# Second sample's chain and router a chunk later, down products in pairs, weighted sum in four visits

**Trace summary.** The page is one execution under the profiler, slowest core; times in us unless marked ns, Lnnn a source line. Parts: engine busy times, 40 slices in busy tenths (PEclk is TensorE's granted clock), DMA queues, the critical chain, the costliest instruction groups (busy, mean ns, idle before and its releaser), DMA issues.

```text
span 148.7 us, 3206 instructions; the slowest of 8 cores (147.8 to 148.7 us)
## 1 busy us (share of the span) xinstructions
PE 129.9 (87%) x1186; PEld 79.5 (53%) x1186; DVE 97.6 (66%) x205; ACT 80.0 (54%) x155; POOL 80.6 (54%) x132
## 2 busy tenths in 40 slices
PE   7877994789999899989998998999979799997880
PEld 2232632444554455445633442589779587885770
DVE  6189993997888978896991254334757617436652
ACT  0313916599788677768777677633257313451102
POOL 8802847979765649884568533045763410906011
PEclk9999999999999999999999999999999999999998
DMA  4793247310144640000330000267600027970002
GB/s 75 194 336 109 73 135 169 126 53 23 43 133 117 153 111 4 4 4 0 57 110 4 0 4 0 70 182 188 140 0 4 4 74 184 207 177 4 0 0 71
DMA packets 9760, 12.44 MB, mean 84 GB/s; under 512 B 1824, under 2 KB 6368, under 8 KB 9736
## 3 DMA queue, kind: packets, MB, share of 16 engines
q1 hardware_dynamic: 8160, 10.67, 27.5%
q10 hardware_dynamic: 1584, 1.56, 3.8%
HBM read 8.75 MB, written 0.59 MB: 63 GB/s over the span
## 4 chain that ended last, share of the span: by engine, by line
PE 48%; ACT 11%; DVE 11%; issue 7%; POOL 3%; POOLq 1%; DVEq 0%; ACTq 0%
PE psO L984 13%; PE psR L971 8%; ACT probs L743 7%; PE psO L1042 4%; PE psA L797 3%; PE psA L799 3%; PE psA L798 3%; PE psR L803 3%; PE psA L941 3%; PE psA L934 2%; PE psR L1042 2%; PE psR L808 2%; DVE a L439 1%; DVE sh L1299 1%; DVE marked L1258 1%
## 5 line engine op out<-in xcount | busy, mean ns | idle before, releaser
L743 ACT ACTIVATE probs<-psR 128x512 f32<-128x512 f32 x80 | 42.8, 602 | 13.6 <-PE psR L971 13.6
L567 POOL TENSOR_SCALAR_AFFINE_SELECT probs<-probs 128x512 f32<-128x512 f32 (+1 forms) x40 | 21.8, 547 | 18.8 <-ACT probs L743 15.5
L971 PE MATMUL psR<-qs,ks 64*128 64x384 bf16 (+3 forms) x128 | 22.3, 301 | 2.8 <-ACT probs L743 1.7
L1115 DVE TENSOR_REDUCE mx<-psA 128x2 f32<-128x1024 f32 x16 | 19.5, 1221 | 4.5 <-PE psA L941 4.4
L765 ACT ACTIVATE silus<-psA 128x512 f32<-128x512 f32 x18 | 10.7, 598 | 21.5 <-PE psA L799 21.5
L934 PE MATMUL psA<-ks,qs 64*128 64x128 bf16 (+3 forms) x128 | 20.3, 298 | 1.9 <-DVE ks L1103 0.9
L984 PE MATMUL psO<-probs,v 128*18 128x512 f32 (+3 forms) x256 | 21.7, 437 | 0.1
L941 PE MATMUL psA<-bits 64*128 64x128 bf16 (+1 forms) x256 | 18.3, 202 | 0.0
L971 PEld LDWEIGHTS psR<-qs,ks 64*128 64x128 bf16 x128 | 6.8, 94 | 18.1 <-ACT probs L743 10.2
L941 PEld LDWEIGHTS psA<-bits 64*128 64x128 bf16 x256 | 14.0, 94 | 4.1
L1118 DVE TENSOR_REDUCE mx<-psA 128x2 f32<-128x768 f32 x16 | 15.2, 949 | 0.0
(11 more groups left out here) (167 smaller groups left out, 250.0 us busy)
## 6 DMA issues: line engine op xcount, KB each, us to landing
raw<-in_w SPq DMA_DIRECT2D x2, 576.0 KB, 7.5
qs<-parts SPq DMA_DIRECT2D x12, 96.0 KB, 2.2
ks<-bounce_c SPq DMA_DIRECT2D x2, 512.0 KB, 8.8
probs<-bounce_c SPq DMA_DIRECT2D x2, 512.0 KB, 8.8
ks<-parts SPq DMA_DIRECT2D x9, 96.0 KB, 2.2
w2c<-in_w SPq DMA_DIRECT2D x1, 576.0 KB, 5.4
xb<-in_x SPq DMA_DIRECT2D x1, 512.0 KB, 4.3
qs<-bounce_c SPq DMA_DIRECT2D x4, 128.0 KB, 3.2
```

What stands on the lines that cost most here:

```text
L567: nc.gpsimd.affine_select(out=at, in_=at, compare_op=ALU.is_ge, fill=0.0, base=0, pattern=pattern, channel_multiplier=-1).then_inc(causal_ ...
L743: nc.scalar.activation(probs[:, j % 2, 2 * u + half, :], ring_bank("b", 2 * s + half)[:, :], ACT.Exp, scale=SCALE).then_inc(ring_freed_act, 1)
L971: last = nc.tensor.matmul(bank[:, at:at + T - P * kt], ks[b][rows, pair, P * kt:P * kt + P], qs[b][rows, pair, P * kt:T], start=True, stop ...
L1115: last = nc.vector.tensor_reduce(maxima[:, :, u // 2, 3], slot, AX_X, ALU.max)
```

**Starting point.**

| | before |
|---|---|
| median of 3 runs | 150.75 us (150.55 to 150.9) |
| the profiled execution's own time | 150.44 us |
| its span, slowest core (all: 147.8 to 148.7) | 148.7 us |
| mean granted TensorE clock, by core | 0.992 to 1.000 |
| busy: PE | 129.9 us (87%) |
| busy: DVE | 97.6 us (66%) |
| busy: POOL | 80.6 us (54%) |
| busy: ACT | 80.0 us (54%) |
| chain that ended last | PE 48%; ACT 11%; DVE 11%; issue 7%; POOL 3% |

**Task.**

```python
# attention: 16 heads of 8, causal, rotary q and k
scores = einsum("bhqd,bhkd->bhqk", rope(q), rope(k)) * 8 ** -0.5
o = einsum("bhqk,bhkd->bhqd", softmax(where(causal, scores, -inf)), v) @ Wproj + bproj
x = layernorm(x + o)
# router: softmax over 16 experts, best 2 of 4 groups by their largest score, best 4 experts of those
c = chosen_scores(softmax(x @ gate_w.T))            # zero where not chosen
# 16 experts with 64 hidden values, and one shared expert with 128
y = einsum("tei,eid,te->td", silu(x @ w1) * (x @ w3), w2, c)
z = (silu(x @ ws1) * (x @ ws3)) @ ws2
out = layernorm(x + y + z)
```

**Modification.** Of the second sample's items, `ta` moves behind the down products of its chunk, `td` goes from chunk 5 (behind the down product) to chunk 6 (ahead of it), `te` and the router's VectorE work from chunk 6 to 7, `ct` from chunk 8 (ahead of the down product) to 9 (behind it). The GpSimd root of the second sample's first norm stands at chunk 5 in place of 4, and the last VectorE step of the first sample's second norm at 11 in place of 12. The weightings and down products stand at other chunks, several of them in pairs. In attention, parts 1 and 2 of each group's weighted sum, which stood at one step, stand at one step each. The other edits of the tables keep their values.

```diff
--- before.py
+++ after.py
@@ -69,18 +69,18 @@
 def item_table():
     at = {}
     for j in range(NQ):
-        at[UNITS * j - 3 if j else -5] = [("m", j)]
+        at[UNITS * j + {6: -3, 7: -3}.get(j, -3) if j else -5] = [("m", j)]
     for k in range(NQ // 2 - 1):
-        at.setdefault(2 * UNITS * k + UNITS + 9, []).append(("ta", k))
-    for step, one in ((26, ("tb", 0)), (28, ("tc", 0)), (33, ("td", 0)), (35, ("te", 0)), (39, ("ct", 0))):
+        at.setdefault(2 * UNITS * k + UNITS + (9, 9, 9)[k], []).append(("ta", k))
+    for step, one in ((26, ('tb', 0)), (28, ('tc', 0)), (33, ('td', 0)), (35, ('te', 0)), (39, ('ct', 0))):
         at.setdefault(step, []).append(one)
     return at
 
 
 ITEM_AT_STEP = item_table()
 
-ITEM_BETWEEN = {2: [("ta", 3)], 3: [("tb", 1)], 6: [("te", 1)], 8: [("ct", 1)]}
-ITEM_AFTER = {3: [("tc", 1)], 5: [("td", 1)], 11: [("y1", 1), ("y1", 2), ("y1", 3)]}
+ITEM_BETWEEN = {3: [('tb', 1)], 6: [('td', 1)], 7: [('te', 1)]}
+ITEM_AFTER = {2: [('ta', 3)], 3: [('tc', 1)], 9: [('ct', 1)], 11: [('y1', 1), ('y1', 2), ('y1', 3)]}
 
 
 def items_of_chunk(n):
@@ -88,10 +88,8 @@
 
 
 HIDDEN_AT_STEP = {37: 0, 39: 1}
-WEIGHT_AT = {2: [1], 3: [2], 4: [3], 5: [4, 5], 6: [6], 7: [7], 8: [8], 13: [10], 15: [11], 16: [12],
-             18: [13, 14, 15, 16, 17]}
-DOWN_AT = {2: [0], 3: [1], 4: [2], 5: [3], 6: [4, 5], 7: [6], 8: [7], 9: [8], 12: [9], 14: [10], 16: [11], 17: [12],
-           18: [13, 14]}
+WEIGHT_AT = {3: [1, 2, 3], 6: [4, 5], 7: [6], 9: [7], 10: [8], 13: [10], 14: [11, 12, 13], 16: [14, 15, 16], 18: [17]}
+DOWN_AT = {3: [0, 1], 5: [2, 3], 6: [4], 7: [5], 8: [6], 9: [7], 10: [8], 14: [9, 10], 15: [11, 12], 18: [13, 14]}
 TAIL = (15, 16, 17)
 LAST_CHUNK = max(*DOWN_AT, *WEIGHT_AT)
 RING = 3
@@ -131,7 +129,7 @@
 
 
 PARTS_OF_SUM = (0, 1, 3, 2)
-WEIGH_AT = {0: (0,), 2: (1, 2), 3: (3,)}
+WEIGH_AT = {0: (0,), 1: (1,), 2: (2,), 3: (3,)}
 CAUSAL_FOR_PART = (3, 4, 4, 5)
 
 
@@ -164,20 +162,9 @@
 SPLIT_AT = {-3: (0, 0), -2: (1, 0), -1: (0, 1), 0: (1, 1), 1: (0, 2), 2: (1, 2)}
 ROUND_AT = {-2: (0, 0), -1: (1, 0), 0: (0, 1), 1: (1, 1)}
 COPY_V_AT = -2
-SIDE_AT_STEP = {
-    28: [("norm1", 0, 0, 2)],
-    30: [("norm1", 0, 2, 3)],
-    36: [("start", 0, 0, 4), ("groups", 0, 0, 5)],
-    37: [("experts", 0, 0, 4)],
-}
-SIDE_AT_CHUNK = {
-    3: [("norm1", 1, 0, 2)],
-    4: [("norm1", 1, 2, 3)],
-    6: [("start", 1, 0, 4), ("groups", 1, 0, 5), ("experts", 1, 0, 4)],
-    10: [("norm2", 0, 0, 3)],
-    12: [("norm2", 0, 3, 4)],
-}
-ROOT_AT_STEP, ROOT_AT_CHUNK = {29: (0, 0)}, {4: (1, 0), 10: (2, 1)}
+SIDE_AT_STEP = {28: [('norm1', 0, 0, 2)], 30: [('norm1', 0, 2, 3)], 36: [('start', 0, 0, 4), ('groups', 0, 0, 5)], 37: [('experts', 0, 0, 4)]}
+SIDE_AT_CHUNK = {3: [('norm1', 1, 0, 2)], 4: [('norm1', 1, 2, 3)], 7: [('start', 1, 0, 4), ('groups', 1, 0, 5), ('experts', 1, 0, 4)], 10: [('norm2', 0, 0, 3)], 11: [('norm2', 0, 3, 4)]}
+ROOT_AT_STEP, ROOT_AT_CHUNK = {29: (0, 0)}, {5: (1, 0), 10: (2, 1)}
 
 
 class Chain:
```

**Forecast.** TensorE was taken to set the time in the expert chunks, with the weights' broadcast limiting the gain. 150.75 us less 3.3 us for an earlier tail, with zero for attention, gave 147.4 us, range 146.3 to 149.3.

**Effect.** New time over old: 0.9883, so faster.

| | before | after |
|---|---|---|
| median | 150.82 us (150.55 to 150.9, 4 runs) | 149.06 us (148.71 to 149.38, 4 runs) |
| profiled execution's own time; span of the slowest core | 150.44; 148.7 us | 148.77; 147.0 us |
| spans of the eight cores | 147.8 to 148.7 us | 143.9 to 147.0 us |
| mean granted clock by core | 0.992 to 1.000 | 0.987 to 1.000 |

The ratio is 0.9883, 95% interval 0.9854 to 0.9911: 1.2% faster, where 2.2% was forecast (147.4 us, range 146.3 to 149.3). The chances of the forecast call a change under 2% the same, so what came out is the outcome that had been given 0.05.

What follows compares the result with a forecast made beforehand.

Steps and rivals of the forecast that it cites:

- the outcome that had been given 0.05: Whole kernel: time the same, meaning a change under 2%, chance 0.05; faster had 0.86 and slower 0.09.
- The stalls of 1.16, 1.04, 0.87 and 0.56 us go: Expert chunks: TensorE's idle stretches before the x1 transposes and down products of chunks 7, 11, 13, mostly removed; 3.63 us in all.
- the router's wait is covered when the down product of chunk 7 moves: Chunk 7: moving its down product behind chunk 9's up products covers the 1.04 us wait caused by late router weights.
- The router came 1 us later: Second sample's router: about a chunk later in TensorE's order, but only about 1 us later in time.
- The broadcast of the weights limits the end, 1 us later, at 134.6 us: End of chunks: the last part of the broadcast weights limits the gain, landing at 134.6 us against 133.6 before.
- two GpSimd products of 1.29 us each: After the last broadcast part: two GpSimd products follow, to 137.2 us, before the tail can start.
- The forecast's gain of 3.3 us in the chunks: Expert chunks: the tail can start some 3.3 us earlier, the whole gain counted.
- 139.5 and 137.2 us: Before the tail: when chunk 13's down product waited before the change, and when the two GpSimd products were expected to end.
- In the attention steps nothing waits for the masks, and I count zero: Attention: the weighted sum's second part comes one step earlier, nothing waits there for masks today, effect zero.
- The rival named, a wait for the causal mask in each group, 5.1 us in all: Attention: second part waits up to 0.64 us for its mask in eight groups, making 152.5 us; slower had chance 0.09.

**Why the prediction was right in the chunks and wrong about attention.**

The change made the kernel faster, 150.82 to 149.06 us, a ratio of 0.9883 (0.9854 to 0.9911). The main cause is that TensorE's waits in the expert chunks went: on the slowest core its idle time there fell from 3.79 to 0.56 us, and the time from the third chunk to the tail fell from 44.9 to 41.2 us (median of eight cores). The second cause took back almost half. At the end of attention TensorE idled 1.50 us (0.69 before), 1.03 us of them for the first sample's router (0.22 before), and behind that wait its granted clock fell from 2.4 to 1.2 GHz on five of the eight cores, so that the third chunk began 1.55 us later than before on the slowest core. The metric is the slowest core: the three cores whose clock held took 143.9 to 144.5 us, the five others 145.6 to 147.0. With the old three visits put back in the changed kernel the time was 147.94 us (ratio 0.9842) and no core's clock fell there; with the four visits alone, in the kernel before, it was 152.33 us, a loss of 1.1% (ratio 1.0106, interval 1.0038 to 1.0174).

From the slowest core before (span 148.7 us) to the slowest after (147.0 us); `m` is TensorE's small product of the row maxima, one for each of the eight groups of attention, and the tail is the last down products, of chunks 15 to 17:

| stretch | before | after | difference |
|---|---|---|---|
| start to the first item `m` | 25.47 us | 25.32 us | -0.15 |
| first to second `m` | 8.44 | 8.44 | 0 |
| second to eighth `m` (six groups) | 44.98 | 44.07 | -0.91 |
| eighth `m` to the first chunk | 9.17 | 9.40 | +0.23 |
| first chunk to the turned router weights | 3.28 | 4.11 | +0.83 |
| turned weights to the third chunk | 4.54 | 6.09 | +1.55 |
| third chunk to the tail | 45.53 | 41.63 | -3.90 |
| tail to the end | 7.29 | 7.94 | +0.65 |

**The stalls of 1.16, 1.04, 0.87 and 0.56 us go: right.** The forecast had them removed by the new order. On the slowest core after, 0.56 us of idle time is left in the chunks where there were 3.79. The claim that the router's wait is covered when the down product of chunk 7 moves also held: with the items and the router a chunk later but the old weightings and down products, the wait for x1 was gone too, with 0.36 us in front of a down product in its place, while the router's wait grew from 1.04 to 2.18 us. The router came 1 us later, as forecast: its last step started 20.31 us behind the third chunk before and 21.30 after.

**The broadcast of the weights limits the end, 1 us later, at 134.6 us: right in kind, and luck in the size.** Measured from the third chunk, the last part came 37.75 us later before and 39.10 after (133.63 less 95.88, 136.53 less 97.43), so 1.35 us later. The sum had the tail start behind two GpSimd products of 1.29 us each. They took 2.97 us in place of 2.57, beside VectorE's own weighting, which took 1.59 us there and 0.68 elsewhere. The tail's first tile then took 1.53 us in place of 0.83, which accounts for the +0.65 in the table; on five of the other seven cores it took 0.83 to 0.99 us. The forecast's gain of 3.3 us in the chunks met what came (3.90 less 0.65, so 3.25 us), but it does not follow from the sum's own figures: 139.5 and 137.2 us are 2.3 us apart.

**"In the attention steps nothing waits for the masks, and I count zero": the step that failed.** It was right that nothing waits for the masks. But attention and its end did not come to zero: together with the start they put the third chunk 1.55 us later (95.88 to 97.43; the rows ahead of the last of these cancel), and 1.55 us is what parts the 3.25 us from the 1.70 us by which the slowest core's span shrank. Zero was wrong three times.

- The finer visits feed ScalarE more evenly: over the six groups it waited 9.0 us for scores in place of 9.8, TensorE was busy for the same time (42.61 and 42.64 us), and the six groups took 0.9 us less in every kernel that had the four visits.
- In the seventh group the second part now stands in front of the scores of step 36. ScalarE's wait for those scores grew from 0.17 to 0.94 us, and the router's exponential stands behind them in its line. So TensorE was early and the router weights were not: the first chunk started 0.83 us sooner, the weights' transposes at the same time, and the idle time there rose from 0.69 to 1.50 us.
- Then came the clock. From the weights' transposes to the third chunk a core whose clock held took 4.54 us (90.85 to 95.39) and one whose clock fell 6.08 (90.89 to 96.97): 1.54 us.

Where four dummy matmuls filled the wait of 1.03 us the clock held there on all eight cores (148.06 us, ratio 0.9809). Where the seventh group alone had its three visits back the wait was 0.23 us, the clock held, the 0.9 us stayed, and the ratio was 0.9693 (0.9612 to 0.9774).

That 149.06 us lies inside the range of 146.3 to 149.3 is therefore partly luck: a gain of 0.91 us in the groups that nobody had counted stood against the loss behind them. Without that gain the sum would be 149.06 + 0.91 = 149.97 us, an estimate, which lies past the range.

The Trainium skill, "TensorE: Matmul & The Clock Gate", section "What's actually happening", says that the array's clock gate has two settings, half and full, chosen by how busy the array has been of late, and that the monitor runs free of the kernel's start. The traces agree on the levels (0.50 and 1.00). They also fit the second point: of cores with the same 1.50 us of idle time in one execution some fell and some did not.

**The rival named, a wait for the causal mask in each group, 5.1 us in all:** it did not come. Over the six groups TensorE's idle time in front of the weighted sum's products was 0.1 us before and 0.1 after. The rival that mattered was another engine's order, not another wait of TensorE's own.

What stays open: the intervals of the change and of the change with three visits overlap (0.9854 to 0.9911 and 0.9761 to 0.9922). That the visits cost the change time rests on the loss that they make alone, on the traces, and on the run with one group put back, whose interval is clear of the change's. The clock's fall was counted in one profiled execution of each kernel.

**What to carry to other kernels.**

When work is moved earlier on an engine, look at which other engine's line it now stands in front of: 0.8 us of products placed ahead of one pair of scores held back a router chain of small steps that ended on another engine 4.5 us later, so that TensorE came early and the chain did not. A wait on TensorE is priced by its own length only while the clock holds; here 0.8 us more of idle time cost 1.54 us more behind it, and where the slowest of eight cores is the metric, a fall on some of them sets the time (145.6 to 147.0 us where it fell, 143.9 to 144.5 where it held). When items of a chain move by a chunk, the down products that depend on the delayed engine have to move too, or one wait goes and another grows (1.04 to 2.18 us here).

**What the runs showed of the hardware.**

- At the same place in the program, no core of the 24 in three kernels lost its clock behind 0.69 to 0.95 us of idle time in all, 9 of 16 did behind 0.47 and 1.03 us with 0.39 us of matmuls between them, and none of eight did where the second gap was filled. Cores of one execution with the same gaps differed.
- While the clock was down the 512-column products followed each other at 0.43 us (93.98 and 94.41 on core 5 after) where 0.23 is usual, and the fall cost 1.54 us.
- Of two SBUF-to-SBUF products of 128x512 at once, one on VectorE and one on GpSimd, the one that started second was the longer for it. After, on core 2: VectorE from 131.64 us took its usual 0.69 us and GpSimd from 131.68 us took 1.78 in place of 1.29; then GpSimd from 136.53 us took 1.29 and VectorE from 136.78 us took 1.59. Before, on core 3: GpSimd from 133.63 us took 1.29 and VectorE from 133.99 us took 1.48. The Trainium skill, "GPSIMD Engine Reference", section "Specifications", lists the SBUF interfaces as shared with VectorE, with contention where a VectorE instruction has two SBUF inputs; these rows agree.
